# A fused LayerNorm, windowed attention and int8 gate: the row scan of LayerNorm in two parts, and 48 matmuls ahead of the first chunk taken out

**Trace summary.** The page is one execution under the profiler, slowest core; times in us unless marked ns, Lnnn a source line. Parts: engine busy times, 40 slices in busy tenths (PEclk is TensorE's granted clock), DMA queues, the critical chain, the costliest instruction groups (busy, mean ns, idle before and its releaser), DMA issues.

```text
span 872.8 us, 13841 instructions; the slowest of 8 cores (867.7 to 872.8 us)
## 1 busy us (share of the span) xinstructions
PE 720.8 (83%) x4721; PEld 363.8 (42%) x4721; DVE 529.9 (61%) x1083; ACT 420.2 (48%) x481; POOL 17.2 (2%) x36
## 2 busy tenths in 40 slices
PE   0008988999999899998999899899899998999984
PEld 0004434444444444444444444444444444444442
DVE  4653105776666666666667776666666666666643
ACT  0001025655555555555555555555555565555541
POOL 7000000000000000000000000000000000000000
PEclk9999999999999999999999999999999999999996
DMA  8999004454454544455444444444455444444421
GB/s 168 194 215 190 15 12 81 108 104 108 109 106 113 96 89 101 91 110 109 109 109 107 99 95 101 109 103 109 103 109 109 109 102 93 99 95 99 86 61 60
DMA packets 194067, 91.31 MB, mean 105 GB/s; under 512 B 180296, under 2 KB 180680, under 8 KB 194000
## 3 DMA queue, kind: packets, MB, share of 16 engines
q1 hardware_dynamic: 188816, 79.95, 40.9%
q0 software_dynamic: 4608, 8.39, 6.1%
q10 hardware_dynamic: 576, 2.10, 0.8%
HBM read 37.98 MB, written 16.78 MB: 63 GB/s over the span
## 4 chain that ended last, share of the span: by engine, by line
PE 47%; DVE 30%; issue 13%; DMA 6%; ACT 2%; DVEq 1%; SPq 0%; ACTq 0%
PE p_proj L524 26%; PE p_av L624 13%; PE p_sc L513 5%; DVE sm L257 4%; DVE scr L395 4%; DVE scr L384 4%; DVE sm L247 4%; DVE bfp L341 3%; DMA scr<-rhst 3%; DVE scr L375 3%; DVE scr L253 3%; DMA scr<-x 2%; PE p_sc L560 1%; DMA bfp<-bfp 1%; PE p_sc L563 1%
## 5 line engine op out<-in xcount | busy, mean ns | idle before, releaser
L524 PE MATMUL p_proj<-wbf,bfp 128*128 128x512 bf16 x1536 | 353.2, 380 | 33.5 <-ACT bfp L427 12.4
L524 PEld LDWEIGHTS p_proj<-wbf,bfp 128*128 128x128 bf16 x1536 | 144.3, 98 | 208.2 <-issue 54.0
L624 PE MATMUL p_av<-wbf,bfp 128*128 128x512 bf16 x512 | 118.2, 384 | 4.0 <-DMA bfp<-bfp 2.8
L489 ACT ACTIVATE scr<-scr 128x1024 f32<-128x1024 f32 x32 | 33.8, 1057 | 174.9 <-DVE scr L375 174.9
L524 PE MATMUL p_proj<-qrhs,bfp 128*128 128x512 bf16 x512 | 115.8, 379 | 1.0 <-ACT bfp L474 1.0
L371 DVE SCALAR_TENSOR_TENSOR scr<-p_proj,sm,scr 128x512 f32<-128x512 f32 x32 | 24.0, 751 | 123.4 <-PE p_proj L524 123.3
L624 PEld LDWEIGHTS p_av<-wbf,bfp 128*128 128x128 bf16 x512 | 49.6, 99 | 68.6 <-issue 13.9
L524 PEld LDWEIGHTS p_proj<-qrhs,bfp 128*128 128x128 bf16 x512 | 50.0, 98 | 61.8 <-issue 1.7
L341 DVE TENSOR_TENSOR bfp<-bfp,mstd_s 128x2048 bf16<-128x2048 bf16 x60 | 71.0, 1222 | 4.2 <-ACT bfp L437 4.2
L427 ACT CAST bfp<-p_proj 128x1024 bf16<-128x1024 f32 x32 | 32.4, 1012 | 76.8 <-PE p_proj L524 76.8
L560 PE MATMUL p_sc<-bfp 128*128 128x65 bf16 x512 | 40.0, 195 | 35.4 <-DVE bfp L341 18.7
(11 more groups left out here) (65 smaller groups left out, 833.4 us busy)
## 6 DMA issues: line engine op xcount, KB each, us to landing
scr<-x SPq DMA_DIRECT2D x32, 512.0 KB, 4.3
y<-scr SPq DMA_DIRECT2D x32, 512.0 KB, 2.9
bfp<-bfp SPq DMA_TRANSPOSE x192, 3.2
scr<-rhst ACTq DMA_DIRECT2D x4, 512.0 KB, 8.1
wbf<-wqt POOLq DMA_DIRECT2D x8, 256.0 KB, 15.7
scr<-rhst SPq DMA_DIRECT2D x4, 512.0 KB
wbf<-wkt POOLq DMA_DIRECT2D x8, 256.0 KB, 25.6
wbf<-wvt POOLq DMA_DIRECT2D x8, 256.0 KB, 38.2
```

Of the source, the lines that this page charges most:

```text
L524: mms.append(lambda kc=kc, half=half: tensor.matmul(p_proj[:, half * 512:(half + 1) * 512], lhs_t[:, lhs_base + kc * 128:lhs_base + kc * 1 ...
L624: mms.append(lambda kc=kc, half=half, c=c: tensor.matmul(p_av[:, half * 512:(half + 1) * 512], bfp2[:, AOT[c % 2] + kc * 128:AOT[c % 2] + ...
```

**Starting point.**

| | before |
|---|---|
| time, median of 2 runs | 875.35 us (875.02 to 875.67) |
| profiled execution: its own time, its span on the slowest core | 874.39 us, 872.8 us |
| PE busy | 720.8 us (83%) |
| DVE busy | 529.9 us (61%) |
| ACT busy | 420.2 us (48%) |
| PE idle just before the first `AVS` matmuls (L560) | 35.4 us, of it 18.7 until DVE L341 |
| PE idle just before the output projection (L624) | 4.0 us, of it 2.8 until a DMA |
| start of the `AVS` output transposes (L192), first and last | 150.1 and 858.5 us |
| granted TensorE clock, 126 to 138 us, 138 to 150 us, 150 to 173 us | 1.00, 0.86, 1.00 |

**Reference program.**

```python
def reference(x, Wq, Wk, Wv, Wo, rhs):        # x [16, 2048, 1024], weights [1024, 1024], f32
    xn = _layernorm(x)                        # over the last axis
    # s: causal sliding-window attention, 16 heads of 64, window 128
    q, k, v = xn @ Wq.T, xn @ Wk.T, xn @ Wv.T
    s = softmax(band(q k^T / 8)) v @ Wo.T     # a 128-row chunk sees itself and the one before
    # g: both sides quantized to int8 by their absmax, then silu
    acc = int8(xn / lhs_scale) @ int8(rhs / rhs_scale)
    g = silu(acc * lhs_scale * rhs_scale)
    return x + s * g
```

**Patch.**

`LN1` is cut in two functions. `LN1A` (sum, mean, centering) stays ahead of the mask multiplications of the next iteration, now written at that iteration's head for chunk i+2; `LN1B` (absolute maximum, reciprocal, scale) follows the mask multiplications. The calls for chunks 0 and 1 before the loop keep both together. The 48 matmuls before the first chunk, and their wait for the first x tile, are left out.

```diff
-            def LN1(c):
+            def LN1A(c):
                 ...   (wait for x, reduce_sum, mean, centering)
+
+            def LN1B(c):
                 am = AMX2[c % 2]
                 ...   (reduce_max, reciprocal, QRA = 127 / absmax -> "qrd")
+
+            def LN1(c):
+                LN1A(c)
+                LN1B(c)
...
             for i in range(-2, nchunk + 2):
+                if 0 <= i + 2 < nchunk and i >= 0:
+                    LN1A(i + 2)
                 if 0 <= i < nchunk:
                     ...   (two mask multiplications -> "e0m", "e1m")
+                if 0 <= i + 2 < nchunk and i >= 0:
+                    LN1B(i + 2)
                 if 0 <= i < nchunk:
                     c = i
                     W(vector, "t", ("ava", c))
...
-                if 0 <= i + 3 < nchunk and i >= -1:
-                    LN1(i + 3)
...
                 "t", ("rsb", 0))
-            Wv(tensor, "lx0", 16)
-            IMM([(lambda r=r: tensor.matmul(p_sc[:, (r % 4) * 512:(r % 4) * 512 + 512],
-                                            ident[:], scr[:, XS[0]:XS[0] + 512],
-                                            start=True, stop=True))
-                 for r in range(48)], "t", ("warm", 0))
```

**Forecast.** TensorE was taken to bound the start, and VectorE and TensorE to take turns in the loop. Prologue, clock and loop terms summed as 875.4 - 29.5 + 4 - 17 = 833 us, range 822 to 849.

**Outcome.** Change in run time: -4.0%.

The changed kernel takes 839.68 us (median of 9 runs) against 874.49 us (8 runs of the kernel before): a ratio of 0.9602, with a 95% interval of 0.9592 to 0.9613, or 34.8 us less. In a few executions the cores of one die ran some per cent slower: the medians in this document include them, the ratios, their intervals and the gains in us that stand beside them, which are worked out from the ratios, do not. The profiled execution took 839.41 us, its span on the slowest core is 837.8 us.

A forecast was written before the change was run, and what follows sets the result against it.

The forecast's parts named there:

- The start of the first q: Prologue: without the 48 matmuls, q of chunk 0 starts near 87 instead of 116.5 us, 29.5 us off the path.
- The clock's price: Prologue: about 4 us given back, because TensorE idles some 14 us before q and may begin at the lower clock.
- The strongest way to no gain: First chunks: the clock stays at the lower level, twelve products eat the gain, about 870 us; within 2%: 0.05.
- The loop, mechanism: Loop: masks end 1.7 us earlier, TensorE's 1.2 us idle there goes, half the gain becomes a wait before the output projection.
- The loop, size: Loop: the output projection waits for its transpose's landing at 403.97 us; 0.55 us less per iteration, 17 us over 31.

**Why the prediction was right, and where a size was off.**

The direction and the main cause were right. The main cause of the 34.8 us is the removal of 48 matmuls that stood between the prologue and the first q product: with them alone left out, the kernel took 850.15 us, 24.6 us less, and its loop did not change (22.87 us per iteration against 22.85). The rest is the order in VectorE's round: with LN1 split alone and the 48 matmuls kept it took 864.15 us, 10.0 us less. Forecast were 25.5 and 17 us, together 833 us.

**The start of the first q.** It was to come near 87 instead of 116.5 us, when the transposed xn is there. It came at 88.92 instead of 116.39 us on the profiled cores, 27.5 us earlier instead of 29.5. The landing was taken 2 us too early: "done by about 87" is the transpose's start and its 4.28 us in SyncE's queue, and the data lands later, in the changed kernel 6.52 us after the issue, of which the queue takes 4.46.

**The clock's price.** 4 us were given back for a start at the lower clock after idle time. The first q product took 6.01 us where it had taken 3.62 us: 2.4 us. With 16 of the matmuls put back, which end about when q can start, it took 3.4 to 3.6 us again on every core. The strongest way to no gain, a low clock through the first chunks, did not happen: the second product had 3.61 us. Both sizes were off by some 2 us and nearly cancelled, which is luck: 25.5 us forecast for the prologue, 24.6 measured alone. The Trainium skill, "TensorE: Matmul & The Clock Gate", section "What's actually happening", says that the throttled state is the default and activity releases it; the two runs agree, as far as 6.01 and 3.61 us for the same 16 matmuls show it. The granted clock does not show it: it is recorded as 1.00 over the 6.01 us as well.

**The loop, mechanism.** The masks end earlier (9.9 us after the eviction that opens VectorE's round, where it was 11.5), TensorE's idle time at the attention product goes, VectorE's sum is unchanged, and the wait reappears ahead of the output projection. All of it is in the profile: 35.4 us of idle time fell to 2.6 at the attention product and grew from 4.0 to 26.5 at the projection. That this new wait sets the iteration is shown by taking it out: with the projection reading the chunk before, the changed kernel took 820.64 us, 19.6 us less. The same edit in the kernel before was worth only 5.9 us.

**The loop, size: the term that was mis-sized.** The prediction said that the projection starts when its transpose has landed, at issue plus 2.5 us (403.97 us, where it had started at 404.57), and so made the iteration 0.55 us shorter, 17 us in all; its own two times give 0.60. Measured are 0.28 us per iteration and 8.7 us over 31 (10.0 us for the split alone, interval 8.5 to 11.4). From issue to the first matmul it is 2.75 us, not 2.5: 0.25 us lie between the landing and TensorE's start. The trace of the kernel before had that figure: in its chain of waits the transpose of xn ends at 137.97 us and TensorE starts at 138.22, behind a piece of 0.25 us called "issue":

```profile
137.97 0.25 issue
138.22 5.31 PE p_proj L524 x16
```

Moreover the transpose was issued 0.07 us later in VectorE's round than before (12.55 against 12.48 us). With both, 0.60 us of slack give 0.60 - 0.25 - 0.07 = 0.28 us, which is what the iteration gained. Two small delays took half of a small difference, and 31 iterations made 8 us of it; that is nearly all of what separates 833 from 839.68 us.

**What to carry to other kernels.**

An operation that is moved behind the one somebody waits for does not go away: follow the same engine to the next thing that is wanted from it, and the gain per iteration is the smaller of the two slacks, here 0.28 us where TensorE had stood still for 1.1. When the gain is a difference of two nearly equal paths, sum both to the consumer's first instruction, with the time from landing to start taken from a wait in the same trace, and take the landing itself from the record of landings, for the queue's time (4.46 us here) can end well before it (6.52). Matmuls that only keep the engine busy should end before the real work can start: 48 of them cost 24.6 us net, and 16 kept the first product at 3.6 us without an advantage in the total that could be measured.

**What the runs showed of the hardware that had not been expected.**

The clock record can miss a start. In the kernel after, the stretches view of core 1 (us of the stretch, then busy time and records of PE, PEld, DVE, ACT and POOL, granted clock, DMA share, GB/s) has the clock at 1.00 while the first q product takes 6.01 us:

```profile
88.00:92.00 4.00, 3.08 (x8) 1.18 (x9) 1.49 (x3) 0.00 (x0) 0.00 (x0) 1.00 0.00 1
92.00:96.00 4.00, 2.93 (x10) 0.92 (x8) 0.00 (x0) 0.97 (x1) 0.00 (x0) 1.00 0.00 0
```

The product starts at 88.92 us, and only 8 matmuls begin in the 3.08 us that are left of the first stretch, where some 14 would at 3.61 us for 16. That a low clock made it long is thus inferred from its length, and from the run with 16 matmuls just ahead, where the length was gone. A later slow spell is in the record: in the kernel before, 136 to 145 us, the granted clock is 0.81, and the second q product takes 5.30 us.

The same idle time does not always bring the clock down. Ahead of the second q product TensorE waited for 2.5 to 2.6 us on every core of the kernel after; it then took about 5.4 us on five cores and 3.7 us on three, with the granted clock at 0.72 from 111 to 117 us on core 0, one of the five, and at 1.00 from 112 to 118 us on core 1, one of the three. In the kernel before, after 2.5 to 2.9 us, it took 5.3 us on six cores and 3.6 us on two. With the 16 matmuls put back, waits of 0.93 us stood ahead of 5.30 us on core 3 and of 3.61 us on core 5. What tells the cores apart was not tried.
